# Gated MinLSTM with FFN: first-tile load order over two DMA queues, and the place of the routing flag in the last tile

## The diff under test

Group 0 of the first tile is loaded in two halves of 256 features, one on SyncE's queue and one on ScalarE's; then groups 1 and 3 follow on SyncE's and group 2 on ScalarE's (before: groups 0, 1, 2 on SyncE's and 3 on ScalarE's). The wait of group 0's statistics asks for both halves. The fillers behind the transposes of groups 1 and 3 go from 14 and 2 to 13 and 0. In the last tile the call of `routing_flag` moves from before the low parts of the hidden layer to behind them.

```diff
@@ block.sync
-            for s in range(SB - 1):
+            sp.dma_start(x_tok[:, 0, 0:DF], x_v[:, 0, 0:DF]).then_inc(x0_loaded[0], 16)
+            for s in (1, 3):
                 sp.dma_start(x_tok[:, s, :], x_v[:, s, :]).then_inc(x0_loaded[s], 16)
@@ block.scalar
             act.preload_act_table(ACT.Sigmoid)
-            act.dma_start(x_tok[:, SB - 1, :], x_v[:, SB - 1, :]).then_inc(x0_loaded[SB - 1], 16)
+            act.dma_start(x_tok[:, 0, DF:D], x_v[:, 0, DF:D]).then_inc(x0_loaded[0], 16)
+            act.dma_start(x_tok[:, 2, :], x_v[:, 2, :]).then_inc(x0_loaded[2], 16)
@@ block.vector
             def x0_stats(s):
-                dve.wait_ge(x0_loaded[s], 16)
+                dve.wait_ge(x0_loaded[s], 16 * (1 if s else 2))
@@ block.vector, one_tile
-                if last:
-                    routing_flag()
-
@@ block.vector, one_tile, last tile
                     for f in range(KF):
                         hid_lo_part(t, f)
+                    routing_flag()
                     for m in range(HALVED[0]):
                         gated(m)
@@ block.tensor
             keep_busy(22)
-            for s, filler in enumerate((8, 14, 4, 2)):
+            for s, filler in enumerate((8, 13, 4, 0)):
                 pe.wait_ge(xn_ready, s + 1)
```

## The computation

```python
xn = layernorm(x)                                  # x: 8192 tokens x 512
z  = sigmoid(xn @ [W_zf|W_zs] + b_z);  ht = xn @ [W_hf|W_hs] + b_h
h  = scan(h[s] = (1 - z[s]) * h[s-1] + z[s] * ht[s])          # over the tokens
attn = sigmoid(h @ W_g + b_g) * h
shared = square(relu(xn @ Ws1)) @ Ws2
prob = trunc(one_hot(top2(xn @ Wr)) weighted with softmax(top2))   # non-zero only if a weight is exactly 1
routed = sum over 8 experts of prob * (square(relu(xn @ W1)) @ W2)
out = x + attn + shared + routed
```

## Where the time went without the edit

| what | value |
|---|---|
| time, median of 3 runs | 718.48 us (718.09 to 719.69) |
| time of the profiled execution | 717.93 us |
| its span | 716.0 us |
| TensorE (PE) busy | 707.8 us, 99% |
| VectorE (DVE) busy | 531.0 us, 74% |
| ScalarE (ACT) busy | 241.6 us, 34% |
| chain that ended last | PE 98%, DVE 1%, DMA 1% |
| DMA, first 12.5 us / whole span | 252 / 98 GB/s |

### Profiler output for the unedited kernel

The page is one execution under the profiler, slowest core; times in us unless marked ns, Lnnn a source line. Parts: engine busy times, 40 slices in busy tenths (PEclk is TensorE's granted clock), DMA queues, the critical chain, the costliest instruction groups (busy, mean ns, idle before and its releaser), DMA issues.

```text
span 716.0 us, 9918 instructions
## 1 busy us (share of the span) xinstructions
PE 707.8 (99%) x3176; PEld 587.7 (82%) x3176; DVE 531.0 (74%) x893; ACT 241.6 (34%) x405; POOL 26.8 (4%) x42
## 2 busy tenths in 40 slices
PE   8999999999999999999999999999999999999996
PEld 8888888888888888888888888888888888888876
DVE  6898676776768768677786777767687686867756
ACT  3643323323233332333333233232333423333231
POOL 6000000000000000000000000000000000000000
PEclk9999999999999999999999999999999999999999
DMA  8935416153251633416254162542515334061502
GB/s 258 184 90 117 119 30 140 67 125 110 59 117 59 138 96 93 107 38 149 83 117 118 27 139 69 121 113 57 119 59 136 99 86 113 36 149 26 117 1 61
DMA packets 117247, 70.49 MB, mean 98 GB/s; under 512 B 11504, under 2 KB 108272, under 8 KB 117232
## 3 DMA queue, kind: packets, MB, share of 16 engines
q1 hardware_dynamic: 115232, 68.86, 39.6%
q10 hardware_dynamic: 1840, 1.44, 0.7%
q0 software_dynamic: 160, 0.01, 0.0%
HBM read 37.77 MB, written 16.78 MB: 76 GB/s over the span
## 4 chain that ended last, share of the span: by engine, by line
PE 98%; DVE 1%; DMA 1%; POOL 0%; issue 0%; ACT 0%; SPq 0%
PE pj L793 97%; DMA x_tok<-in_L_attn_x_dram 1%; PE tp L793 0%; DVE stats L507 0%; DVE xn_q L513 0%; DVE xT_lo L521 0%; PE pj L907 0%; POOL mean_rstd L345 0%; DVE mean_rstd L509 0%; ACT gate L447 0%; DVE yT L668 0%; DVE gate L665 0%; POOL var_eps L343 0%; DVE y L670 0%; SPq L268 0%
## 5 line engine op out<-in xcount | busy, mean ns | idle before, releaser
L586 DVE SCALAR_TENSOR_TENSOR zh<-pj,bias,z 128x512 f32<-128x512 f32 x64 | 48.0, 751 | 103.7 <-PE pj L793 92.4
L404 ACT ACTIVATE z<-pj,bias 128x512 f32<-128x512 f32 x64 | 44.0, 688 | 232.5 <-PE pj L793 230.0
L793 PE MATMUL pj<-xT_hi,wz_hi 128*128 128x512 f32 (+1 forms) x260 | 100.4, 386 | 0.0
L793 PE MATMUL pj<-xT_lo,wz_hi 128*128 128x512 f32 (+1 forms) x260 | 100.3, 386 | 0.0
L793 PE MATMUL pj<-xT_hi,wz_lo 128*128 128x512 f32 (+1 forms) x260 | 100.3, 386 | 0.0
L793 PE MATMUL pj<-xT_hi,wh_hi 128*128 128x512 f32 x256 | 99.6, 389 | 0.0
L793 PE MATMUL pj<-xT_hi,wh_lo 128*128 128x512 f32 x256 | 99.6, 389 | 0.0
L793 PE MATMUL pj<-xT_lo,wh_hi 128*128 128x512 f32 x256 | 99.6, 389 | 0.0
L793 PE MATMUL pj<-h_hi,wg_hi 128*128 128x512 f32 (+1 forms) x256 | 98.9, 386 | 0.0
L793 PE MATMUL pj<-h_lo,wg_hi 128*128 128x512 f32 (+1 forms) x256 | 98.7, 386 | 0.0
L793 PE MATMUL pj<-h_hi,wg_lo 128*128 128x512 f32 (+1 forms) x256 | 98.7, 386 | 0.0
(11 more groups left out here) (94 smaller groups left out, 1130.1 us busy)
## 6 DMA issues: line engine op xcount, KB each, us to landing
x_q<-in_L_attn_x_dram SPq DMA_DIRECT2D x64, 256.0 KB, 5.2
x_tok<-in_L_attn_x_dram SPq DMA_DIRECT2D x15, 1024.0 KB, 5.4
xn_q<-x_tok SPq DMA_DIRECT2D x240, 64.0 KB, 2.1
out_dram<-y SPq DMA_DIRECT2D x60, 256.0 KB, 4.3
gate<-in_L_attn_W_g_dram SPq DMA_DIRECT2D x4, 256.0 KB, 8.1
x_tok<-in_L_attn_x_dram SPq DMA_DIRECT2D x3, 256.0 KB, 4.4
hid<-in_L_ffn_Ws_dram SPq DMA_DIRECT2D x4, 128.0 KB, 6.0
w_in<-in_L_ffn_Ws_dram SPq DMA_DIRECT2D x1, 512.0 KB, 12.0
```

The costliest lines, as they stand in the source:

```text
L404: act.activation(z[:, c % 2, :], u[:, :], ACT.Sigmoid, bias=bias[:, c:c + 1]).then_inc(z_a_ready, 1)
L586: dve.scalar_tensor_tensor(zh[:, c % 2, :], pj_bank(Z_H + 2 * c + 1)[:, :], bias[:, K + c:K + c + 1], z[:, c % 2, :], ALU.add, ALU.mult).t ...
L793: mm = pe.matmul(dst, st, mv, start=(i == 0 and j == 0), stop=end)
```

## Measured

| | before | after |
|---|---|---|
| median of 11 runs, one beside the other | 718.48 us | 716.91 us |
| lowest and highest of the 11 | 717.81 and 719.69 us | 716.58 and 717.50 us |
| time of the profiled execution | 717.93 us | 717.35 us |
| its span | 716.0 us | 715.5 us |

The account below looks back on a forecast made before the run. The prediction took TensorE to be in step from the first product to 710 us, so gains come from an earlier first product and later gaps closed. Sum: 718.48 - 0.60 - 0.18 = 717.70 us, range 717.1 to 718.4 us.

Parts of the forecast that it names:

- What sets the time: Whole run: TensorE is in step from the first product to 710 us, so an earlier first product counts.
- load term: Start of the first tile: group 1 lands 0.65 us earlier, of which 0.55 to 0.6 us comes through; 0.6 us taken.
- fillers that end at 6.5 us: TensorE's start: the 22 fillers hold group 0's transposes until 6.5 us, so 0.55 to 0.6 us comes through.
- The fillers that were taken out: TensorE's start: two fillers, 0.22 us, hardly a gain of their own; removing them only allows the shift.
- The flag: Last tile: low parts end about 0.35 us earlier, closing TensorE's 0.18 us gap before the FFN's output.
- The other side: Start: half-length rows and one more issue delay group 1 or z weights about half a microsecond; 718.9 us, chance 0.04.

## Afterwards

### Why the prediction had the right direction and the wrong size

The main cause of the 1.52 us (means: 718.48 us before, 716.96 after) is the new load order of the first tile: alone it brought the kernel to 717.22 us, 1.26 of the 1.52 us.

- **What sets the time: right.** TensorE is in step from its first product to the last tile. Over the eight traced executions the time minus the start of the first product is 705.5 to 705.6 us with the flag in its old place (first product at 11.63, 12.01, 12.38, 12.61 and 14.67 us) and 705.2 to 705.4 us with the flag moved (12.11, 12.88 and 13.69 us). An earlier first product is passed on to the end in full.
- **The size of the load term: wrong, 0.6 us forecast, 0.96 us measured.** The forecast held that the landing of group 1 is what counts, put its shift at half of the 1.29 us between the landings of groups 0 and 1, and took 0.05 us off for fillers that end at 6.5 us. Against the lower group of before (718.18 us), the loads alone gave 0.96 us. Three things were off. Half was too little: over four traces with the old order the statistics of group 1 start at 5.65, 5.88, 5.99 and 6.16 us, over three with the new one at 4.68, 4.72 and 4.77 us, a shift of 1.2 us (and still 0.88 us between the traces of before and after, though that of before had landed early). Then group 1 is no longer what is waited for: in the trace of the loads alone the chain that ended last passes through no load of x but through GpSimd, which has group 0's standard deviation ready at 5.67 us. The normalising of group 0 starts at 5.71 or 5.72 us in all three with the new order, 0.76 to 1.28 us earlier than in the four with the old one, and from the trace of before to that of the loads alone the first product moves with it, by 0.75 us. And the fillers end at 6.48 us only where the clock is still low: in the profiled run of the loads alone they end at 5.81 us and hold up nothing. With groups 0 and 1 whole on a queue each, the kernel took 717.53 us, 0.65 us below the lower group; that this is also half of 1.29 us is chance, as the estimate was made for group 0 in halves. The halves gave the other 0.31 us: group 0 lands at 3.3 to 3.6 us in place of 4.04 us.
- **A mechanism left out: the clock.** The forecast began at 718.48 us, the median of three runs that reached from 718.09 to 719.69, and gave that spread no term. It is two groups, 718.18 and 719.41 us, a quarter of the runs in the upper one, and the loads do away with the upper one as well, worth 0.30 us of the mean (718.48 to 718.18): the 33 runs of the changed kernel, of the loads alone and of whole groups on two queues show no such second group. In the profiled run of before TensorE had no work for 0.57 us between fillers at 1.2 GHz and the first real transposes, though there the clock had risen at 6.44 us, in time for them. Three more fillers in the old kernel left no run in the upper group (mean 718.07 us); eight fewer left none in the lower one (mean 719.66 us), and in its trace the clock rose only at 12.56 us, behind the transposes of groups 0 and 1. The earlier loads close that gap from the other side. That the upper runs of the unchanged kernel are those in which the clock rose late is inferred from this; none of them was traced. The Trainium skill's page "TensorE: Matmul & The Clock Gate" (section "Part 1: The HAM clock gate") says that the point at which the clock goes up differs from run to run of one kernel; the traces agree, as far as one execution each of five kernels with the same 22 fillers can show it: the rise is at 4.73, 4.98, 6.44, 6.65 and 7.52 us.
- **The fillers that were taken out: right.** They were forecast as hardly a gain of their own. The changed kernel (716.96 us) lies 0.26 us below the loads alone, and the move of the flag alone accounts for 0.30 us; nothing is left for them, though no run took them out alone. The traces agree: with the two fillers and without them the first product starts 0.69 us after the start of the last four transposes, and 0.14 to 0.16 us after the end of the low part of the weights.
- **The flag: right mechanism, 0.18 us forecast, 0.30 us measured** (718.18 to 717.88 us). The gap of 0.18 us in front of the FFN's output closed as said. From the start of the last matmul ahead of that gap to the start of the last 24 matmuls of the kernel the traces show 11.72 us before and 11.44 us after, 0.28 us less: the first matmuls after the wait had also come 0.30 and 0.24 us apart in place of 0.23, which the forecast left out.
- **The other side** was rows of half the length and one more issue that delay group 1 or the z weights. Group 1 did not come later in any trace, and the split of the z weights started at 9.73 us, against 10.14 us.

The sum by the runs: 0.30 us for the upper group, 0.96 us for the loads, 0.26 us for flag and fillers together make 1.52 us; it closes by construction, as each is the step from one mean to the next. The forecast named the second and the third and had them at 0.78 us.

### What to carry to other kernels

Look at all the times before taking a base: where they lie in two groups, ask what in the kernel can fall either way, since a single trace shows one of the two. Ahead of the first real work of TensorE, filler that ends early while the clock is low can leave the first work at the low level, as with gaps of 1.54 and 2.61 us in the traces with 14 fillers (that 0.57 us can do it too is inferred from the times); size it to reach the work's arrival at the low level's pitch, or make the work come earlier. When loads stand at the head of a kernel, put onto each queue first what is needed first, share the very first piece between the queues, and look at what is waited for next: here it was GpSimd, and a still earlier landing would have met that wait.

### What the runs showed of the hardware

- A low clock at the start is not seen in the views' clock column here: it reads 1.00 up to 12.4 us in the trace whose fillers ran at half pace, because the clock record begins only with the rise, at 12.35 us in that trace. The pace of equal matmuls and the time of that first entry are the evidence. This is how the view by windows (start:end us, length, busy time and count of each engine, PEclk, DMA share, GB/s) shows that run, the changed kernel with 14 fillers:

```profile
6.30:9.80 3.50, 3.49 (x17) 3.49 (x18) 2.85 (x7) 0.60 (x1) 1.50 (x4) 1.00 1.12 337
```

  and so the same stretch of the changed kernel, with 28 matmuls in place of 17:

```profile
6.30:9.80 3.50, 3.50 (x28) 3.48 (x28) 2.84 (x7) 1.27 (x3) 1.50 (x4) 1.00 1.11 333
```

- Sharing one load of 256 KB between two queues made it land at 3.3 to 3.6 us, where alone at the head of one queue, beside another load, it landed at 4.0 to 4.7 us. The Trainium skill's page "DMA: Bandwidth & Descriptors" (section "Issuing engines are not separate DMA queues") says that transfers of all issuing engines run on the same DMA engines and interleave. The rates agree: over the first 13 us the mean is 246 GB/s before and 247 GB/s after; what the order changes is which bytes are complete first.
- With the new load order alone the next wait at the start is GpSimd, through which the chain that ended last passes: it issues five bias loads of 0.52 to 0.76 us each until 4.70 us, and takes up the variance of group 0, ready at 4.20 us, only at 4.77 us.
